# Joining the convolution and the scan of a MetaFormer layer in one block, with a shorter warm-up, a new last unit and new instruction orders

## The chip, the cores and the metric

One core of one Trainium2 chip. The metric is device time in microseconds (us) for one execution of the whole kernel, median of several runs. Engines: TensorE (PE: matmuls and transposes; PEld is its weight load), VectorE (DVE), ScalarE (ACT), GpSimd (POOL), and SyncE (SP), which here issues all DMAs.

## The reference

The input x is 16 images of 128 channels by 64 x 64. In short:

```
v   = LayerNorm over channels of x, clipped to [-1, 1], rounded to 8 bits, times 0.6
fv  = v + 0.1 * v^3                                # per element, after padding by 1
o_i = conv3x3(fv, g_pos[i] - g_neg[i])             # i = 0, 1, 2
c   = adc(o_2) + 4*adc(o_0) + 2*adc(o_1) + adc(o_2)   # adc: scale, round, clip
x1  = x + c * output_factor + bias
t   = tokens of x1: [16, 4096, 128]
wx  = LayerNorm over channels of t, times W^T
wx  = BatchNorm of wx over all 65536 tokens, gamma, beta
y_n = sigmoid(wx_n + y_{n-1} V^T)                  # 4096 steps in sequence, y_{-1} = 0
out = t + y, back as [16, 128, 64, 64]
```

## The kernel before

**First phase, the convolution.** The work comes in 32 units, two to an image; a unit is two slabs (h = 0, 1) of 1024 positions. The 3x3 convolution is done by a short transform along rows: each of the three weight sets needs six components (m0 to m5), and each component nine matmuls of 512 columns, because data and weights are split into high and low halves of 16 bits. So a unit has 18 components, 162 matmuls. Around them the functions of the other engines are, in order:

- `stats_x`, `means_x` (DVE), `std_x` (ACT), `reciprocal_x` (DVE), `normalise` (ACT, eight activations), `dac` (DVE), `transpose_q` (PE), `square` (ACT), `cubic` (DVE): from x to the row buffer `wide`.
- `rows_apart`, `pair_34`, `pair_05` (POOL), with `thirds`, `doubles`, `fourfolds` (ACT) and `inner_rows`, `pair_12` (DVE) for the first units; from a certain unit on (`FIRST`) all of it is POOL's `transform`. Then `high` (ACT) and `low` (POOL) split the result in two halves.
- `m1` ... `m5` on PE, with copies of the banks by ACT (`copy_m1`, `copy_m3`, `copy_sum`), combinations by DVE (`difference_12`, `write_w0`, ...), and rounding by ACT (`round_y0`, `round_y12`, `round_y3`). A later component of the same pair of banks waits for the rounding of an earlier one.
- `adc_clip`, `sum_1`, `sum_2` (DVE), `scale_out` (ACT, L805), `residual` (POOL, L539, adds x): this is t.
- For each quarter (h, t) of a unit's t: `transpose_t` (PE), `stats_t`, `means_t` (DVE), `std_t` (ACT), `reciprocal_t` (DVE), `times_w` (PE), `w_normalise` (ACT), `transpose_w` (PE), `copy_wx` (ACT), `bn_tile` (DVE, statistics for the batch norm). The banks are one each: `transpose_t` and `transpose_w` share `tw_bank`, `times_w` has `wt_bank`.

t and wx are stored to scratch in device memory. The order of each engine's calls is written out by hand: a list for units 0 to 3, a loop of five turns over four units each (`step`, units 4 to 23), and a list for units 24 to 31. Before the first component can start, the weights g must be loaded, differenced (POOL, `difference`), and scaled by a power of two taken from their largest value: `largest` (DVE) gives it per partition, `largest_of_all` (POOL, L454) over partitions by `partition_all_reduce`; `scales`, `sum_taps`, `weights_high` (ACT) and `weights_low` (DVE) follow.

At the end of the first phase DVE aggregates all 128 groups of statistics (L2444), and the scale and shift of the batch norm come from that.

**Second phase, the scan**, in a block of its own. The 4096 steps are cut in 32 chunks of 128, which run side by side as columns; a step is done for four groups of four images: a matmul with V (PE, L3371), scale and add (DVE, L3299), sigmoid (ACT, L3271). The chunks' start values come from a warm-up over the last 16 steps of the chunk before (`WARM` = 2 windows of 8 steps). `set_start` (DVE) copies the end values, shifts them by a chunk and writes them back; PE waits for that. Then 16 windows of 8 steps follow. Loads of wx and t and the stores of out are 2 MB for a window, four slots each for wx and t; POOL adds y to t in two halves of a window (L3254), SP stores the sum, and SP loads the next t into a slot when its store has landed, the next wx when DVE has used the old one. The wx of the last two windows stays on the chip. At the end the scan's last values are compared with the warm-up's (`drift`); if they differ by over 2^-18, 31 further sweeps follow.

Four windows of wx (without the last image) are already loaded late in the first phase (`prefetch`). The rest of a block's DMAs start after the block before has ended:

```
for h in range(2):                                      # end of the first block's SP list
    sp.wait_ge(s[f"t_stored{h}"], 16 * UNITS)
    sp.wait_ge(s[f"wx_stored{h}"], 16 * UNITS)          # L432
...
for what, slab, u, bufs, slot in PREFETCH:              # first of the second block, L3166
    sp.dma_start(windows.chip[bufs][slot][:, IMAGES - 1]...)   # the last image
```

## Time and profile before

| | us |
|---|---|
| median of 3 runs | 1768.06 (1766.72 to 1769.69) |
| profiled execution, own time | 1771.95 |
| its span, first to last instruction | 1770.2 |
| PE busy | 1620.0 (92%) |
| DVE busy | 1383.3 (78%) |
| POOL busy | 1272.4 (72%) |
| ACT busy | 1268.7 (72%) |

Busy shares are averages over stages with different limits: a start without matmuls, the long convolution, the last units, the warm-up and the scan. Each is to be read by itself. In rows of the timeline the columns are start, duration, engine, line, operation, output and inputs, shape, count, and in brackets the idle time of the engine before it and what ended it.

### The profile page before, as it was taken

How to read it: one execution, taken by the hardware profiler on the slowest of the kernel's cores; microseconds unless marked ns; L12 is line 12 of the kernel's file. 1: busy time of each engine (PE TensorE's matmuls, PEld its weight loads, DVE VectorE, ACT ScalarE, POOL GpSimd, SP SyncE). 2: the span in 40 equal slices, each digit the busy share in tenths (PEclk: the TensorE clock that was granted, in tenths of full speed). 3: DMA queues.
4: the chain of work that ended last, by engine and by line, in shares of the span. 5: the costliest groups of instructions: out<-in, count | busy, mean ns of one | idle time of the engine just before them, and what ended most of it. 6: DMA issues, size and time to landing. Idle time of an engine off the chain costs nothing. (4 is left out here: it accounts for less than half of the span.)

```text
span 1770.2 us, 31964 instructions
## 1 busy us (share of the span) xinstructions
PE 1620.0 (92%) x8898; PEld 958.4 (54%) x8898; DVE 1383.3 (78%) x4036; ACT 1268.7 (72%) x2850; POOL 1272.4 (72%) x902
## 2 busy tenths in 40 slices
PE   0299989999999999999999999999999998699974
PEld 0044545555555555555555555555555555588764
DVE  7799987787878787878787878887977656688864
ACT  4477877777777777777777777767775555599874
POOL 4756988787888787878787878886969311058657
PEclk9999999999999999999999999999999999699987
DMA  3022332322333233222323223222222223989998
GB/s 143 12 74 70 108 108 96 96 98 95 99 101 100 95 98 96 96 97 96 96 96 98 96 96 96 96 84 96 96 72 72 72 92 114 364 335 419 429 411 332
DMA packets 94981, 240.68 MB, mean 136 GB/s; under 512 B 5712, under 2 KB 72016, under 8 KB 88400
## 3 DMA queue, kind: packets, MB, share of 16 engines
q1 hardware_dynamic: 94800, 238.57, 37.7%
q8 instruction: 76, 1.25, 0.3%
q14 instruction: 105, 0.86, 0.2%
HBM read 137.89 MB, written 100.66 MB: 135 GB/s over the span
## 5 line engine op out<-in xcount | busy, mean ns | idle before, releaser
L2514 PE MATMUL bank<-arena,Uh 128*128 128x512 f16 x1728 | 546.0, 384 | 36.3 <-POOL arena L536 30.1
L2514 PE MATMUL bank<-H,Uh 128*128 128x512 f16 x864 | 332.3, 385 | 2.0 <-DVE bank L1593 1.1
L2514 PE MATMUL bank<-H,Ul 128*128 128x512 f16 x864 | 332.1, 384 | 0.0
L2514 PE MATMUL bank<-arena,Ul 128*128 128x512 f16 x864 | 332.1, 384 | 0.0
L2514 PE MATMUL bank<-L,Uh 128*128 128x512 f16 x864 | 332.1, 384 | 0.0
L2514 PEld LDWEIGHTS bank<-arena,Uh 128*128 128x128 f16 x1728 | 169.4, 98 | 234.1 <-issue 35.0
L722 ACT ACTIVATE arena<-arena,nm_x,rk_x 128x128 int16<-128x128 f32 x512 | 203.9, 485 | 47.0 <-DVE nm_x L1544 40.0
L3371 PE MATMUL zp<-y_w,vt 128*128 128x128 f32 x1152 | 202.6, 327 | 29.6 <-ACT y_w L3271 17.2
L3254 POOL TENSOR_TENSOR arena<-arena,y_w 128x2048 f32<-128x2048 f32 x32 | 144.9, 4542 | 113.9 <-ACT y_w L3271 113.9
L542 POOL TENSOR_TENSOR arena<-arena 128x1024 f32<-128x1024 f32 x64 | 152.3, 2380 | 98.3 <-ACT arena L812 98.3
L3271 ACT ACTIVATE y_w<-z,shift 128x128 f32<-128x128 f32 x576 | 192.7, 396 | 33.5 <-DVE z L3299 16.0
L3371 PEld LDWEIGHTS zp<-y_w,vt 128*128 128x128 f32 x1152 | 177.4, 201 | 55.0 <-ACT y_w L3271 30.3
L1650 DVE BATCH_NORM_STATS2 st_t<-bank 128x6 f32<-128x128 f32 x512 | 113.5, 284 | 117.7 <-PE bank L2486 115.6
L536 POOL TENSOR_TENSOR L<-arena,H 128x448 f16<-128x448 f32 (+1 forms) x96 | 118.6, 1247 | 108.8 <-ACT H L763 108.6
L536 POOL TENSOR_TENSOR arena<-arena 128x448 f16<-128x448 f32 (+1 forms) x96 | 118.1, 1245 | 94.7 <-ACT arena L763 94.7
L825 ACT ACTIVATE arena<-bank,rs_t 128x128 f32<-128x128 f32 x512 | 145.3, 370 | 36.1 <-issue 26.2
L3299 DVE SCALAR_TENSOR_TENSOR z<-arena,scale,zp 128x128 f32<-128x128 f32 x384 | 121.0, 347 | 29.6 <-PE zp L3371 11.2
L2495 PE MATMUL bank<-wct,arena 128*128 128x128 f32 x1024 | 139.1, 280 | 4.9 <-ACT arena L825 4.9
L2514 PEld LDWEIGHTS bank<-L,Uh 128*128 128x128 f16 x864 | 84.7, 98 | 106.4 <-issue 1.1
L2495 PEld LDWEIGHTS bank<-wct,arena 128*128 128x128 f32 x1024 | 132.5, 196 | 16.9 <-issue 6.5
L498 POOL TENSOR_TENSOR arena<-arena 128x896 f32<-128x896 f32 (+1 forms) x56 | 133.5, 2384 | 5.1 <-DVE arena L1560 5.1
L2514 PEld LDWEIGHTS bank<-H,Uh 128*128 128x128 f16 x864 | 84.8, 98 | 90.7 <-DVE bank L1593 1.9
(118 smaller groups left out, 3251.1 us busy)
## 6 DMA issues: line engine op xcount, KB each, us to landing
arena<-in_x_tok SPq DMA_DIRECT2D x64, 512.0 KB, 3.4
arena<-in_x SPq DMA_DIRECT2D x64, 512.0 KB, 5.1
t_scratch<-arena SPq DMA_DIRECT2D x64, 512.0 KB, 3.8
wx_scratch<-arena SPq DMA_DIRECT2D x64, 512.0 KB, 3.1
arena<-t_scratch SPq DMA_DIRECT2D x16, 2048.0 KB, 14.9
out<-arena SPq DMA_DIRECT2D x16, 2048.0 KB, 17.9
wx_w<-wx_scratch SPq DMA_DIRECT2D x6, 2048.0 KB, 18.3
arena<-wx_scratch SPq DMA_DIRECT2D x6, 2048.0 KB, 14.9
```

What stands on the lines that cost most here:

```text
L498: nc.gpsimd.tensor_tensor(D[:, 0:n * 4 * K], wide[:, first + 2 * K:first + 2 * K + n * 4 * K], wide[:, first:first + n * 4 * K], ALU.subtr ...
L536: nc.gpsimd.tensor_tensor(L[u.image][there], F[here], H[u.image][there], ALU.subtract)\
L542: nc.gpsimd.tensor_tensor(t_buf[:, h, :], t_buf[:, h, :], x_buf[:, h, :], ALU.add)\
L722: last = nc.scalar.activation(q[:, tile_cols(k)], x_tok_buf[:, h, tile_cols(k)], ACT.Identity, bias=nm_x[:, h, k:k + 1], scale=rk_x[:, h, ...
L825: last = nc.scalar.activation(wn[:, t, k, :], wt_bank[:, tile_cols(k)], ACT.Copy, scale=rs_t[:, 2 * h + t, k:k + 1])
L1650: last = nc.vector.bn_stats(st_t[:, 2 * h + t, k, :], tw_bank[:, tile_cols(k)])
L2495: last = nc.tensor.matmul(wt_bank[:, tile_cols(k)], t_cols(h, t, k), wct[:, :], start=True, stop=True)
L2514: ins = nc.tensor.matmul(by_k(bank[u.pair(k)][:, :]), weights[:, c, g, tap, :], data, start=first and n == 0, stop=n == 3 * TAPS - 1, skip ...
L3254: last = nc.gpsimd.tensor_tensor(tt, tt, yy, ALU.add)
L3271: nc.scalar.activation(y_w[:, slot, g * GI:(g + 1) * GI, jj, :], z[:, g, jj % 2, :, :], ACT.Sigmoid, bias=shift[:, 0:1]).then_inc(y_ready[ ...
L3299: nc.vector.scalar_tensor_tensor(out=z[:, g, jj % 2, :, :], in0=wx[:, g * GI:(g + 1) * GI, jj, :], scalar=scale[:, 0:1], in1=cols(zp[g][jj ...
L3371: nc.tensor.matmul(cols(zp[g][jj % 2]), vt[:, :], prev_y(slot, jj, g), start=True, stop=True)\
```

## The change

1. **Start.** `partition_all_reduce` of the weights' maximum is replaced by a reduction on DVE, a PE matmul with the identity that lays the 128 maxima in one row, a reduction and the bit mask on one partition, and a PE matmul with a row of ones that spreads the result. The x tokens of unit 1 are loaded into a buffer of their own, early. Only the border rows of `wide` are zeroed. Unit 3 goes through POOL's `transform` instead of the shared functions (`FIRST` 4 to 3).
2. **Orders.** The lists of all engines for the first and last units, and the loop's `step` on every engine, are new.
3. **Last units.** Units 30 and 31 transpose t into `ln_bank`; unit 31 has `bank_c` for half of its `times_w`. Unit 31's t is made by DVE (`finish`), POOL having added the bias to x before. All of unit 30's t work on PE now stands ahead of the last components of unit 31.
4. **Batch norm.** The statistics of units 0 to 29 are aggregated early (`aggregate_most`); at the end 8 groups are aggregated and combined with them.
5. **One block.** The scan's code follows in the same block. Six windows of wx and the first of t are loaded ahead of the end; the last image of the two kept windows comes from the chip's buffer instead of device memory. The memory for this is shared with H1, L1, Uh and Ul.
6. **Scan.** 12 warm-up steps; no copy back of the start values: at a chunk's first step PE reads them shifted, with a second matmul for chunk 0. POOL keeps the copy for the test. In the last window POOL adds six steps, DVE the last two by groups, and out is stored in two halves. The test's maximum over partitions goes through PE.

```diff
+    def largest_in_rows():
+        dve.wait_ge(s["gmax_ready"], TAPS)
+        nc.vector.tensor_reduce(gall[:, :], gmax[:, :], AX.X, ALU.max).then_inc(s["gall_ready"], 1)
+    def largest_to_row():
+        pe.wait_ge(s["gall_ready"], 1)
+        nc.tensor.matmul(wt_bank[0:1, CH:2 * CH], gall[:, 0:1], ident[:, :], start=True, stop=True)
...
+    def finish(u, h):
+        dve.wait_ge(s["sum2_done"], u.count(2, h + 1))
+        dve.wait_ge(s["x_biased"], h + 1)
...
+        nc.vector.scalar_tensor_tensor(out=t_buf[:, h, :], in0=y_slab(0, h), scalar=so_col[:, 0:1],
+                                       in1=x_buf[:, h, :], op0=ALU.mult, op1=ALU.add).then_inc(s["t_ready"], 1)
...
+    def t_bank(u):
+        return ln_bank if u.i is None and u.n >= UNITS - 2 else tw_bank
...
     # DVE, start
     means_x(Unit(0), 0)
+    reciprocal_x(Unit(0), 0)
     stats_x(Unit(0), 1)
-    half_ident()
-    reciprocal_x(Unit(0), 0)
...
     # POOL, start
     difference(0)
+    rows_apart(Unit(0), 0)
     difference(1)
+    pair_34(Unit(0), 0)
     difference(2)
...
     # ACT, loop step (new order, from copy_wx on)
+    copy_wx(U.at(-3), 1, 1)
+    std_x(U.at(4), 0)
+    round_y0(U.at(-1), 2)
     high(U.at(2), 0, "34")
+    high(U.at(2), 0, "05")
     high(U.at(2), 0, "12")
+    normalise(U.at(4), 0)
+    std_t(U.at(-2), 0, 1)
     copy_m3(U, 0)
+    copy_sum(U, 0)
+    std_t(U.at(-2), 1, 0)
+    round_y12(U.at(-1), 2)
     round_y3(U.at(-1), 2)
...
     # PE, loop step
     transpose_w(U.at(-3), 1, 1)
+    m5(U.at(-1), 2)
+    m2(U, 0)
+    m3(U, 0)
     times_w(U.at(-2), 0, 0)
+    m1(U, 1)
     m4(U, 0)
+    m3(U, 1)
...
     # DVE, end of the first phase
+    scan.begin(dve)                     # two memsets, one of the scan's start values
...
-    nc.vector.bn_aggr(mean_var[:, :], bn_sums[:, :, :]...)
+    nc.vector.bn_aggr(mean_last[:, :], bn_sums[:, MOST:2 * SLABS, :]...)
+    # then six small operations: gap, spread, mean, variance
...
     # SP, end of the first phase
+    prefetch(0) ... prefetch(3)         # after store_wx(Unit(29), 1)
...
+    prefetch(4), prefetch(5)            # wait for the last components; after store_wx(Unit(30), 1)
+    prefetch(6)                         # t, after store_t(Unit(31), 1)
+    scan.last_kept(sp)                  # two copies from wx_buf, after store_wx(Unit(31), 1)
...
-    for n in range(WARM):
-        window(n, n * WIN)
+    for n, first, n0 in WARM_UP:        # 4 steps of the first window, 8 of the second
+        window(n, n0, first)
...
-    nc.vector.tensor_copy(ends[:, :, :], last_y).then_inc(ends_copied, 1)
-    dve.wait_ge(ends_copied, v + 1)
-    nc.vector.tensor_copy(last_y[:, :, 1:K], ends[:, :, 0:K - 1])
-    nc.vector.memset(last_y[:, :, 0:1], 0.0).then_inc(start_ready, 1)
...
+    # PE, first step of a chunk
+    nc.tensor.matmul(zz[:, :, 0], vt[:, :], zero_col[:, :], start=True, stop=True)
+    nc.tensor.matmul(zz[:, :, 1:K], vt[:, :], yy[:, :, 0:K - 1], start=True, stop=True)
...
+    # DVE, last window, per group
+    tt = t_w[RING - 1][:, imgs, LATE, :]
+    nc.vector.tensor_tensor(tt, tt, y_w[:, (RING - 1) % 2, imgs, LATE, :], ALU.add).then_inc(added_late, 1)
```

## Rows read from the trace of the kernel before

**Rows 1.** Windows: us, busy of PE, PEld, DVE, ACT, POOL, PEclk, DMA, GB/s

```profile
0.00:79.20 79.20, 4.63 (x34) 3.60 (x34) 60.28 (x138) 33.86 (x67) 47.04 (x46) 1.00 0.24 86
200.00:250.00 50.00, 43.85 (x232) 22.83 (x230) 44.97 (x138) 39.43 (x89) 45.33 (x36) 0.93 0.35 117
400.00:800.00 400.00, 397.69 (x2206) 219.93 (x2205) 314.49 (x961) 296.26 (x633) 327.09 (x255) 1.00 0.30 96
1490.00:1531.00 41.00, 21.06 (x104) 18.04 (x101) 18.67 (x64) 16.52 (x42) 4.71 (x2) 0.62 0.77 280
1568.00:1749.30 181.30, 163.97 (x945) 143.12 (x944) 147.94 (x472) 156.62 (x472) 130.97 (x30) 0.93 0.99 409
```

**Rows 2.** Timeline of the start, up to the first component's matmul

```profile
10.47 3.55 DVE L1541 RECIPROCAL rs_x<-sd_x 128x8 f32<-128x8 f32 x1
...
14.48 3.18 ACT L722 ACTIVATE arena<-arena,nm_x,rk_x 128x128 int16<-128x128 f32 x8 [6.24 <-DVE nm_x L1544]
...
46.30 0.38 POOL L456 PARTITION_ALL_REDUCE gall<-gmax  x1 [6.02 <-ACT arena L741]
...
50.26 1.42 DVE L1514 SCALAR_TENSOR_TENSOR Ul<-arena,g_scale,Uh 128x1152 f16<-128x1152 f32 x1
54.01 0.78 POOL L475 TENSOR_TENSOR arena<-arena 128x288 f32<-128x288 f32 x1 [7.32 <-issue]
...
69.50 5.26 DVE L1514 SCALAR_TENSOR_TENSOR Ul<-arena,g_scale,Uh 128x1152 f16<-128x1152 f32 x2 [1.22 <-ACT Uh L710]
71.20 2.35 POOL L536 TENSOR_TENSOR arena<-arena 128x576 f16<-128x576 f32 x1
...
79.27 0.59 PE L2514 MATMUL bank<-arena,Uh 128*128 128x512 f16 x1 [29.03 <-POOL arena L536]
```

**Rows 3.** Timeline near the last components: a component's first matmul, the next one's, two others

```profile
1482.89 0.38 PE L2514 MATMUL bank<-H,Uh 128*128 128x512 f16 x1
...
1484.88 0.38 PE L2514 MATMUL bank<-H,Uh 128*128 128x512 f16 x1
...
1489.73 0.60 PE L2502 MATMUL bank<-ident,arena 128*128 128x128 f32 x4
...
1490.17 1.06 PE L2495 MATMUL bank<-wct,arena 128*128 128x128 f32 x8
```

**Rows 4.** Timeline from the last rounding to the batch norm's scale

```profile
1489.93 0.69 ACT L795 ACTIVATE arena<-bank,cs_col 128x512 int16<-128x512 f32 x1 [0.79 <-PE bank L2514]
...
1493.42 1.24 ACT L812 ACTIVATE arena<-arena,bias_col,so_col 128x1024 f32<-128x1024 int16 x1 [0.97 <-DVE arena L1645]
...
1494.74 2.35 POOL L542 TENSOR_TENSOR arena<-arena 128x1024 f32<-128x1024 f32 x1 [32.73 <-ACT arena L812]
...
1496.46 1.08 PE L2502 MATMUL bank<-ident,arena 128*128 128x128 f32 x4 [2.30 <-ACT arena L825]
...
1519.44 0.60 ACT L834 ACTIVATE arena<-bank 128x512 f32<-128x512 f32 x1 [1.22 <-PE bank L2502]
...
1520.80 3.62 DVE L2444 BATCH_NORM_AGGREGATE mean_var<-bn_sums 128x2 f32<-128x768 f32 x1
...
1524.98 0.16 DVE L2449 TENSOR_TENSOR scale<-gamma_col,dev 128x1 f32<-128x1 f32 x1
```

**Rows 5.** SP's wait from 1440 to 1531: us, times, longest

```profile
SPq L432 <- DMA wx_scratch<-arena: 7.3, 1, 7.3
```

**Rows 6.** Timeline: first sigmoids of the warm-up and of the scan

```profile
1531.07 1.28 ACT L3271 ACTIVATE y_w<-z,shift 128x128 f32<-128x128 f32 x4 [4.81 <-DVE z L3299]
...
1556.19 1.17 ACT L3271 ACTIVATE y_w<-z,shift 128x128 f32<-128x128 f32 x3 [2.67 <-DVE z L3299]
```

**Rows 7.** Chain of waits in order of time, a stretch of the scan: start, us, what

```profile
1554.89 38.51 PE zp L3371 x216
```

**Rows 8.** Timeline of the end: POOL's last four additions

```profile
1740.29 18.39 POOL L3254 TENSOR_TENSOR arena<-arena,y_w 128x2048 f32<-128x2048 f32 x4 [0.98 <-ACT y_w L3271]
```

**Rows 9.** SP's waits from 1555 on, the last one

```profile
SPq L3224 <- DMA out<-arena: 7.5, 1, 7.5
```

More of the change, by code:

```diff
@@ new lines, in _ @@
+            round_y12(Unit(28), 2)
+            copy_wx(Unit(27), 1, 0)
+            w_normalise(Unit(27), 1, 1)
+            round_y0(Unit(28), 1)
+            high(Unit(31), 0, "34")
+            high(Unit(31), 0, "12")
+            round_y0(Unit(28), 2)
+            copy_wx(Unit(27), 1, 1)
+            high(Unit(31), 0, "05")
+            round_y3(Unit(28), 2)
+            copy_m1(Unit(29), 0)
+            scale_out(Unit(28), 0)
+            scale_out(Unit(28), 1)
+            copy_m3(Unit(29), 0)
@@ new lines, in _ @@
+            copy_sum(Unit(29), 2)
+            std_t(Unit(28), 1, 1)
+            round_y3(Unit(29), 1)
+            w_normalise(Unit(28), 1, 1)
+            copy_wx(Unit(28), 0, 1)
+            copy_m1(Unit(30), 0)
+            copy_wx(Unit(28), 1, 0)
+            copy_wx(Unit(28), 1, 1)
+            copy_m3(Unit(30), 0)
+            round_y0(Unit(29), 2)
+            round_y12(Unit(29), 2)
+            round_y3(Unit(29), 2)
+            copy_sum(Unit(30), 0)
+            scale_out(Unit(29), 0)
```

2847 lines of the change are left out of this document (1450 added, 1397 removed).

## The prediction

> **What bounds the kernel now.** I read first the busy shares in slices of the page, then the windows by stage [rows 1], then the timeline of each stage whose windows show PE not full, and last the chain of waits and SP's own waits.
>
> The kernel is five stages with five limits. Up to 79.2 us PE has 4.6 us of work: the weights and the first image's transforms are prepared by DVE (60 us busy) and POOL (47) [rows 1], and the first component starts at 79.27, released by POOL's `low` [rows 2]. From there to 1490 PE is the limit: in 400 to 800 it is busy for 397.7 of 400 us [rows 1], so new orders in the loop can give at most some 3 us over its 20 units; there is more to win or lose only before 250, where 200 to 250 holds 6.2 us without PE work and a granted clock of 0.93 [rows 1]. From 1490 to 1531 PE is half idle at a mean granted clock of 0.62 [rows 1]; here a chain of small steps through PE, DVE and ACT for the last units' t sets the time, and its transposes run at 1.08 us for four [rows 4] against 0.60 before [rows 3], the lower of the clock's two levels (1.2 and 2.4 GHz), after PE had waited. Then come the batch norm's last sums and the warm-up, up to the scan's first sigmoid at 1556.19 [rows 6]. From 1568 to 1749 the DMA queues are busy for 0.99 of the time at 409 GB/s while PE, DVE and ACT all have gaps [rows 1]: the scan is held by its transfers. Profiled span 1770.2 us, own time 1771.95 us, 3.9 us above the median of the runs.
>
> **The change part by part.**
>
> *Start.* The reduction over partitions shows 0.38 us, but POOL is empty for 6.02 us ahead of it and 7.32 us behind it [rows 2]; from 40.28 to 54.01 it does nothing else, 13.7 us, and POOL's work is what releases PE at 79.27. The replacement costs a few operations of at most 0.2 us on DVE and PE. That is not all gain. When both run, a `weights_low` takes 2.6 us (two in 5.26) instead of 1.42 and POOL's `low` 2.35 [rows 2]: they exclude each other. In POOL's empty stretch DVE ran five such operations by its list (three sums of taps, one inner rows, one `weights_low`), at most 5 x 1.42 = 7.1 us that it must now share. 13.7 - 7.1 = 6.6 is left. `half_ident` moves behind `reciprocal_x`, whose 3.55 us [rows 2] kept the first `normalise` waiting 6.24 us; POOL begins with the weights anyway, so I give this 1.4 of the 6.24. The second g load moves behind half a megabyte of x tokens, 1.3 us at 409 GB/s, against which the smaller memset stands. Bounds: 0 (all shared, and work done before the first matmul that stood behind it) and 13.7 + 6.24 = 19.9. I take **8**, near the lower end because rows 2 show the sharing.
>
> The Trainium skill, SBUF — State Buffer, section Who interferes with whom, says that a DVE instruction with two inputs in SBUF and a GpSimd one that reads SBUF block each other for the whole instruction. By it the whole of both lists would be serial, and the removal would give next to nothing; the trace's 2.6 and 2.35 us agree with it for these pairs. It is the second rival below.
>
> *Loop and lists.* Unit 3 on POOL costs POOL more, DVE and ACT less; POOL is full there (45 of 50 us in 200 to 250 [rows 1]). Bounds of all new orders: a gain of 3 + 6 = 9 where PE is idle now, and a loss without a natural limit, the first rival. I take 0: PE is full in the rows, and it does the same work.
>
> *Moved PE work.* Two `times_w` (1.06) and four sets of transposes (0.60) [rows 3] of unit 30, which ran after the last component, now run ahead of it: 2 x 1.06 + 4 x 0.60 = 4.5 us, **a loss**.
>
> *Last unit.* Before, from the end of the last component (the rounding starts at 1489.93) to the end of the last `copy_wx` (1519.44 + 0.60 = 1520.04) are 30.1 us [rows 4]. t of the first slab was ready at 1494.74 + 2.35 = 1497.1, 7.2 us after; `scale_out` began 3.5 us after. `finish` replaces 1.24 and 2.35 and both handovers. Its cost is not in the trace: below, nothing shorter than a `times_w`-sized 1.06, above a `weights_low` of 1.42 for 1152 elements [rows 2]; by the element 1.42 x 1024/1152 = 1.26. So t at about 4.7 and 6.0. POOL's bias addition lies under the last components. Then PE has per quarter two transposes and a `times_w`: 2 x 1.08 + 2 x 1.06 = 4.3 at the lower level, 17.1 for four, and the last copy: 4.7 + 17.1 + 0.6 + handovers = 23.5. At the upper level half of the 17.1 goes, but a quarter's own chain stays: I bound it by 18.5. PE stands still for over 4 us before, as it does now before it slows, so I take 22.5: **7.6 gained**, 6.5 to 11.6.
>
> *From the last copy to the scan.* Before: 1520.04 to 1556.19 [rows 4, 6], 36.15 us. The first sigmoid came 11.0 us after the copy: a 3.62 us aggregation [rows 4], and SP's wait of 7.3 us for the last store [rows 5], behind which the loads of the last image stand. Now 8 groups are aggregated: 3.62 x 48/768 = 0.23 by the element, bounded by the 0.16 of a small operation and 3.62 [rows 4]; I take 0.3. Ahead of it go statistics and the memsets of the start (1.3), behind it some four links of 0.16 and a handover more than before, then the same root, scale and shift, and the table load on ACT. The last image comes from the chip without a wait for the store. First sigmoid at 4.5. A step takes 38.51/27 = 1.43 us (216 matmul records, eight to a step) [rows 7]; 12 are 17.1. The shift of the start values is a second matmul per group, 0.1. 4.5 + 17.1 + 0.1 = 21.7, **14.4 gained**; 10 if the table load or the copies come late, 16 if the aggregation's links overlap. Three windows of t still have to come (6.3 MB, 15 us at 409 GB/s), but POOL needs the first of them a window later.
>
> *Scan.* From its first window on both kernels move 38 transfers of 2 MB (16 out, 12 t, 10 wx), the first when the first wx slot is free. At 0.99 busy [rows 1] nothing in it gets shorter, and the three windows loaded in advance buy nothing more: before, they had arrived by then too. The whole stage only moves forward.
>
> *End.* POOL's four last additions take 18.39, 4.6 each, back to back [rows 8], then SP waits 7.5 us for the store [rows 9]. Now POOL's last piece is 2 of 4 steps, 2.3, then DVE adds four parts of 256 columns, some 0.4 each by 1.42 for 1152, and the first half of the store starts two parts earlier: 0.7 + 0.8 plus half a microsecond of handover, **2 gained**; 0 to 5. The reduction that tests the drift costs nothing as long as this store lands later.
>
> Sum: 8 + 7.6 + 14.4 + 2 - 4.5 = 27.5. Against the profiled time 1771.95 - 27.5 = 1744.5; against the median 1768.06 - 27.5 = **1740**.
>
> **The rivals.** *The loop waits.* In the new ACT step a `normalise` of 3.18 us [rows 2] stands between `copy_wx` and `copy_m3`, `copy_sum`, `round_y12`, `round_y3`; on that last rounding PE's m3(U, 1) waits. ACT from there: four copies of 0.6 and three `high` of about that, two roundings of 0.69 [rows 4], one of double size, 3.18: about 10.3. PE between the same points: five components of 1.99 (1482.89 to 1484.88) and a `times_w` of 1.06 [rows 3], 11. So little slack that a late `high` would show in each unit. For: that sum. Against: ACT has gaps ahead of it. From 27.5/20 = 1.4 us per unit on the kernel gets slower than before; at 2 us it is 1740 + 40 = 1780.
>
> *The start gives nothing*, because DVE and POOL are serial or units 2 to 5 are not ready for an earlier PE: 1740 + 8 = 1748.
>
> *All goes well*: PE stays at the upper level in the last unit (4 more), the start gives 14 (6 more), the 200 to 250 gap closes (4): 1726.
>
> *The test of the warm-up fails* with 12 steps and 31 sweeps of some 200 us follow: over 6 ms. The sigmoid's slope is at most 1/4 and V is orthogonal, so the error after 12 steps is below 5.7 x 4^-12, about 3e-7, under 2^-18 = 3.8e-6: under 1 in 100.
>
> **Chances and range.** Forecast 0.53 (1733 to 1745), start gives nothing 0.22, all goes well 0.17, the loop waits 0.08, of which 0.05 end slower. 0.2% is 3.5 us, about what a measurement of this kernel tells from none. Range 1723 to 1756: it takes in both neighbours with their unknown costs and cuts into the loop's case. Faster 0.93, same 0.02, slower 0.05.
>
> **What would show it.** The first component's matmul near 71 instead of 79.3; in the loop PE busy for over 397 of 400 us, or not; from the last rounding of unit 31 to the last `copy_wx` some 22 us; from there 4.5 to the first sigmoid and 22 to the scan's first step; from that step to the last POOL addition the same 200 us, DMA at 0.99. It is wrong if PE has gaps that recur in each unit, if the first sigmoid still waits for a DMA, or if the scan's stage changes its length.

## The result and the profile after

The changed kernel takes 1757.04 us (median of 5 runs, 1754.35 to 1759.66), the kernel before on the same chip 1768.27 (1766.72 to 1769.69): ratio 0.9935, 95% interval 0.9923 to 0.9947, faster by 0.65%. Forecast were 1740 and a range to 1756; of 27.5 us forecast, 11.2 came. The profiled execution has a span of 1753.2 us and an own time of 1755.01.

The windows of the changed kernel by stage, with the columns of [rows 1]:

```profile
0.00:73.30 73.30, 6.05 (x38) 4.17 (x38) 60.46 (x126) 37.91 (x71) 52.77 (x49) 1.00 0.25 93
200.00:250.00 50.00, 46.92 (x270) 26.24 (x269) 45.36 (x130) 42.25 (x95) 48.13 (x39) 1.00 0.40 126
400.00:800.00 400.00, 396.24 (x2191) 219.48 (x2190) 329.51 (x959) 295.43 (x636) 344.60 (x254) 1.00 0.29 96
1493.00:1534.00 41.00, 29.76 (x167) 26.58 (x167) 30.18 (x107) 26.01 (x76) 0.00 (x0) 0.79 0.95 364
1555.00:1740.00 185.00, 157.50 (x901) 137.30 (x900) 142.46 (x453) 150.80 (x453) 129.71 (x30) 0.92 0.97 399
```

Against [rows 1], PE in the loop (400 to 800) has gone from 397.7 to 396.2 us busy, the stretch after the last component from a granted clock of 0.62 to 0.79, and the scan's transfers from 409 to 399 GB/s at a share of 0.97 in place of 0.99. The timeline of the changed kernel, at the places that [rows 2, 4, 6, 8] show of before:

```profile
8.95 3.18 ACT L764 ACTIVATE arena<-arena,nm_x,rk_x 128x128 int16<-128x128 f32 x8 [0.67 <-DVE nm_x L1588]
...
73.40 16.80 PE L2618 MATMUL bank<-arena,side 128*128 128x512 f16 x64 [28.49 <-DVE side L1558]
...
1495.41 2.47 DVE L1698 SCALAR_TENSOR_TENSOR arena<-arena,so_col 128x1024 f32<-128x1024 int16 x2
...
1496.74 1.12 PE L2587 MATMUL bank<-ident,arena 128*128 128x128 f32 x4 [4.09 <-DVE arena L1698]
...
1503.20 0.63 PE L2587 MATMUL bank<-ident,arena 128*128 128x128 f32 x4 [1.07 <-DVE st_t L1704]
...
1511.03 0.60 ACT L876 ACTIVATE arena<-bank 128x512 f32<-128x512 f32 x1 [0.81 <-PE bank L2606]
...
1512.83 0.37 DVE L2512 BATCH_NORM_AGGREGATE mean_last<-bn_sums 128x2 f32<-128x48 f32 x1
...
1516.13 1.12 DVE L3442 SCALAR_TENSOR_TENSOR z<-arena,scale,bank 128x128 f32<-128x128 f32 x4 [0.98 <-DMA arena<-arena]
...
1516.57 1.28 ACT L3409 ACTIVATE side<-z,shift 128x128 f32<-128x128 f32 x4 [0.69 <-DVE z L3442]
...
1534.47 1.65 ACT L3409 ACTIVATE side<-z,shift 128x128 f32<-128x128 f32 x4 [0.23 <-DVE z L3442]
...
1584.42 1.12 DVE L3442 SCALAR_TENSOR_TENSOR z<-arena,scale,bank 128x128 f32<-128x128 f32 x4 [6.43 <-issue]
1589.15 1.12 DVE L3442 SCALAR_TENSOR_TENSOR z<-arena,scale,bank 128x128 f32<-128x128 f32 x4 [1.86 <-issue]
1637.25 1.12 DVE L3442 SCALAR_TENSOR_TENSOR z<-arena,scale,bank 128x128 f32<-128x128 f32 x4 [5.85 <-issue]
1642.25 1.12 DVE L3442 SCALAR_TENSOR_TENSOR z<-arena,scale,bank 128x128 f32<-128x128 f32 x4 [2.13 <-issue]
...
1723.85 15.80 POOL L3387 TENSOR_TENSOR arena<-arena,side 128x2048 f32<-128x2048 f32 x4 [0.68 <-ACT side L3409]
```

One execution can mislead here: the first profile of before was 3.7 us above its median. Both kernels were profiled a second time (`before_again`, `after_again` below), and the stages, from landmark to landmark, are:

| stage | before, two profiles | after, two profiles | mean change | forecast |
|---|---|---|---|---|
| to the first component | 79.27, 78.70 | 73.40, 74.05 | -5.3 | -8 |
| from there to the last rounding | 1410.7, 1409.0 | 1419.3, 1419.5 | **+9.6** | +4.5 |
| to the end of the last `copy_wx` | 30.1, 27.1 | 18.9, 18.9 | -9.6 | -7.6 |
| to the scan's first sigmoid | 36.2, 39.5 | 22.8, 23.2 | -14.8 | -14.4 |
| to the end of the last POOL addition | 202.5, 200.2 | 205.2, 207.2 | **+4.8** | 0 |
| to the end of the span | 11.5, 11.6 | 13.6, 13.4 | +2.0 | -2 |
| sum | | | -13.4 | -27.5 |

The two stages that PE and the transfers were to fill without change, the convolution and the scan, have got longer. (The scan's stage ends with POOL's last addition, a shorter piece in the changed kernel: in `end_old`, which has the end of before, the stage takes 209.6 us, so like for like it is some 8 us longer.) In the scan the four rows of DVE with 5.9 to 6.4 and 1.9 to 2.1 us ahead of them say "issue": DVE waited for nothing that the profile shows. Both pairs stand where DVE's loop over rounds turns back. The view of the loop's line (L3459), narrowed to the first of these places, has the branch at 1577.7 and the loop's first instruction at 1584.1:

```profile
L3459 DVEq COMPARE_BRANCH  x1: 63/63/63, 1577.7 to 1577.7; - x1
...
L3459 DVEq FUSED_REGOPS  x1: 80/80/80, 1584.1 to 1584.1; - x1
```

In the kernel before, the same loop (L3329) turns in 0.3 us, at 1600.4 and at 1644.6; the first of these turns:

```profile
L3329 DVEq COMPARE_BRANCH  x1: 74/74/74, 1600.4 to 1600.4; - x1
L3329 DVEq FUSED_REGOPS  x1: 80/80/80, 1600.7 to 1600.7; - x1
```

That is what the experiments start from.

### The profile page after: what moved, and what is told of

Its sections match the earlier page's. It is cut to its first block, busy times and chain, and to the rows that moved or that the text cites. A ratio compares the mean times of both kernels' runs of the same rounds, so it can differ in the third digit from the quotient of the medians.

```text
span 1753.2 us, 31772 instructions
## 1 busy us (share of the span) xinstructions
PE 1612.4 (92%) x8880; PEld 952.9 (54%) x8880; DVE 1416.5 (81%) x4029; ACT 1256.1 (72%) x2826; POOL 1320.5 (75%) x914
## 4 chain that ended last, share of the span: by engine, by line
PE 83%; issue 6%; DVE 5%; ACT 3%; POOL 2%; DMA 0%; DVEq 0%; ACTq 0%; SPq 0%; POOLq 0%
PE bank L2618 60%; PE bank L3510 9%; PE bank L2599 6%; PE bank L2587 3%; PE bank L2606 3%; PE bank L2568 1%; ACT arena L764 1%; DVE st_x L1569 1%; POOL arena L3387 1%; DVE arena L1679 0%; DVE nm_x L1588 0%; ACT side L3409 0%; POOL arena L504 0%; DVE st_t L1704 0%; POOL arena L575 0%
## 5 line engine op out<-in xcount | busy, mean ns | idle before, releaser
L2618 PE MATMUL bank<-arena,side 128*128 128x512 f16 x2592 | 601.5, 385 | 38.4 <-DVE side L1558 28.5
L2618 PE MATMUL bank<-side 128*128 128x512 f16 x2592 | 598.1, 383 | 4.3 <-ACT arena L831 3.1
L2618 PEld LDWEIGHTS bank<-arena,side 128*128 128x128 f16 x2592 | 252.4, 98 | 324.6 <-issue 37.6
L2618 PEld LDWEIGHTS bank<-side 128*128 128x128 f16 x2592 | 252.2, 98 | 284.5 <-ACT arena L831 3.6
L3510 PE MATMUL bank<-side,vt 128*128 128x128 f32 x1112 | 195.8, 327 | 26.1 <-ACT side L3409 23.6
L3409 ACT ACTIVATE side<-z,shift 128x128 f32<-128x128 f32 x560 | 187.7, 395 | 31.9 <-DVE z L3442 19.3
L3510 PEld LDWEIGHTS bank<-side,vt 128*128 128x128 f32 x1112 | 171.1, 200 | 50.8 <-ACT side L3409 33.6
L3387 POOL TENSOR_TENSOR arena<-arena,side 128x2048 f32<-128x2048 f32 (+1 forms) x32 | 142.5, 4464 | 62.1 <-ACT side L3409 47.2
L575 POOL TENSOR_TENSOR side<-arena,side 128x448 f16<-128x448 f32 (+1 forms) x96 | 122.7, 1303 | 61.0 <-ACT side L805 60.9
L3442 DVE SCALAR_TENSOR_TENSOR z<-arena,scale,bank 128x128 f32<-128x128 f32 x368 | 116.4, 347 | 38.0 <-issue 16.3
## 6 DMA issues: line engine op xcount, KB each, us to landing
out<-arena SPq DMA_DIRECT2D x15, 2048.0 KB, 19.4
```

The lines of the kernel that those rows point to most:

```text
L575: nc.gpsimd.tensor_tensor(L[u.image][there], F[here], H[u.image][there], ALU.subtract)\
L2618: ins = nc.tensor.matmul(by_k(bank[u.pair(k)][:, :]), weights[:, c, g, tap, :], data, start=first and n == 0, stop=n == 3 * TAPS - 1, skip ...
L3387: last = nc.gpsimd.tensor_tensor(tt, tt, yy, ALU.add)
L3409: nc.scalar.activation(y_w[:, slot, g * GI:(g + 1) * GI, jj, :], z[:, g, jj % 2, :, :], ACT.Sigmoid, bias=shift[:, 0:1]).then_inc(y_ready[ ...
L3442: nc.vector.scalar_tensor_tensor(out=z[:, g, jj % 2, :, :], in0=wx[:, g * GI:(g + 1) * GI, jj, :], scalar=scale[:, 0:1], in1=cols(zp[g][jj ...
L3510: nc.tensor.matmul(cols(zp[g][jj % 2]), vt[:, :], prev_y(slot, jj, g), start=True, stop=True)\
```

## Experiments

Each ratio is to the kernel before, run on the same chip beside it; where it is missing there was one run.

### The spread, and how long the warm-up should be

`after_again` and `before_again` are the two kernels unchanged.

> The changed kernel once more, for how far its own stages move from one execution to the next. Theory A (the phase boundary and the last unit gave what their rows say, and the spread of some 5 us sits in the scan, whose transfers land 4.9 us apart at best and have holes that differ from run to run): the first component's matmul, the last copy of wx and the scan's first sigmoid lie within 1 us of 73.4, 1511.6 and 1534.5, and the length from that sigmoid to the last addition on POOL is another than 205.2 us, by up to 5. Rival B (the spread sits in the convolution, at its start or in waits of PE): the first sigmoid itself moves by more than 2 us, and the scan's length stays within 1 us of 205.2.

> The kernel before once more, under a profile. Its profiled execution was 3.9 us above its median. Theory A: first component at 79.3, first sigmoid of the scan at 1556.2, both within 1 us, and the difference lies in the scan, whose length of 202.5 us comes out other, nearer to 199. Rival B: the first sigmoid comes 2 us or more earlier than 1556.2 and the scan keeps its 202.5.

Measured: 1757.7 us (1755.4 to 1759.8), ratio 0.9943 (0.9928 to 0.9958); `before_again` took 1767.8 us in its one run. First sigmoid of the scan at 1535.7 and 1554.25, scan 207.2 and 200.2. Neither theory alone: in the kernel before both the first sigmoid (1.9 us) and the scan (2.3) moved; in the changed one both by 1 to 2. The profile's "issue" rows are there again, 6.57 and 1.86, 5.92 and 1.92.

`warm16`:

```diff
-        WARM_STEPS = 12
+        WARM_STEPS = 16
```

> The changed kernel with 16 warm-up steps in place of 12, all else as it is. Theory A (the scan is a fixed length of transfers that begins when the first wx slot is free, one window after the scan's first sigmoid, so a later first sigmoid moves the end by as much): slower than the changed kernel by 4 x 1.43 = 5.7 us, 4.5 to 7. Rival (the transfers loaded ahead or a fixed rate of the queue give part of it back): slower by 2 us or less.

Measured: 1753.47 us, ratio 0.9917 (0.9902 to 0.9931): **faster** than the changed kernel (`after_again`, on the same chip) by 4 us with four steps more; the intervals of the two ratios overlap by 0.0003, and the stages show it clearly. Both theories fall. The warm-up took its 5.7 us more (28.6 from the last copy to the scan's first sigmoid in place of 22.8), but the scan took 199.7 us in place of 205 to 207, and its DVE shows no "issue" row at the turns. The loop is the same, instruction for instruction, 291 of them. What differs is where it lies: counted in the built programs, 2481 instructions of DVE precede it in the changed kernel, 2513 with 16 steps, 2520 in the kernel before.

`half_first`:

```diff
-                        z_used(v, r, u)
-                        load_wx(r + 1, u)
+                        z_used(v, r, u, WIN // 2)
+                        load_wx_half(r + 1, u, 0)
+                        z_used(v, r, u)
+                        load_wx_half(r + 1, u, 1)        # for u == 0 alone
```

> The changed kernel, but the wx windows of the first of the four slots are loaded in two halves of four steps, the first half as soon as the first four steps of the old window are used. Theory A (the end is set by when the first transfer of the scan can start, then by the transfers one after the other): the first of them starts 5.5 us earlier, and the kernel is faster by 2 to 5 us. Rival 1 (the scan is set by the handover from store to load of t on SP, or by POOL): within 1 us of the changed kernel. Rival 2 (the halves go out in pieces of 512 bytes and cost the queue more time than whole windows of 16 KB a partition): slower by 1 to 6 us.

Measured: 1760.97 us, ratio 0.9964 (0.9953 to 0.9976), slower than `after_again` by 3.3 us, with intervals that overlap in part; the scan took 210.2. The sign is rival 2's. That the pieces of 512 bytes are the reason was not tried by itself, and DVE's code waits are in this kernel too.

### The place of DVE's scan loop

`pad32` puts 32 instructions that do nothing ahead of the loop, in gaps of DVE:

```diff
+            def idle_waits(n):
+                for _ in range(2 * n):              # two waits make one instruction
+                    dve.wait_ge(s["kf_ready"], 1)   # long since true
...
+            idle_waits(16)
             bn_tile(Unit(29), 0, 0)
...
+            idle_waits(16)
             difference_12(Unit(31), 0)
```

> The changed kernel with 32 idle instructions (waits that are already met) in DVE's list, 16 each ahead of two operations of units 29 and 31 before which DVE stood empty for 2.4 and 2.8 us. Nothing else differs, but DVE's code of the scan's loop begins 32 instructions later, at place 2513 of its stream, where the version with 16 warm-up steps has it (there the loop's two turns back took 0.30 and 0.28 us; in the changed kernel, at place 2481, they took 6.38 and 5.80 us). Theory C (the two turns back of DVE's loop wait for code, depending on where the loop lies in the stream, and that costs the scan some 8 to 10 us): turns back of 0.3 us, scan from first sigmoid to last POOL addition 196 us in place of 205, total 1757.5 - 9.5 = 1748, 1746 to 1751. By the Trainium skill, Runtime: NRT & Kernel Launch, section Instruction fetch mechanics, an engine's code store holds two blocks of 256 instructions and a taken branch to a block outside them waits for a transfer; a loop of 291 instructions touches two blocks or three by its place. Rival (the 16-step version was faster because a later start suits the transfers; the turn back is a symptom): within 2 us of the changed kernel, whatever the turns back show.

Measured: **1747.8 us** (1745.9 to 1749.8), ratio 0.9891 (0.9876 to 0.9906). The scan takes 196.5 us. The same two views of this kernel, the loop's line (here L3466) and the timeline behind the turn:

```profile
L3466 DVEq COMPARE_BRANCH  x1: 63/63/63, 1579.7 to 1579.7; - x1
L3466 DVEq FUSED_REGOPS  x1: 80/80/80, 1580.0 to 1580.0; - x1
```

```profile
1580.35 1.12 DVE L3449 SCALAR_TENSOR_TENSOR z<-arena,scale,bank 128x128 f32<-128x128 f32 x4 [0.36 <-PE bank L3517]
...
1624.30 1.12 DVE L3449 SCALAR_TENSOR_TENSOR z<-arena,scale,bank 128x128 f32<-128x128 f32 x4 [0.37 <-PE bank L3517]
```

Branch to first instruction is 0.3 us in place of 6.4, and DVE waits for PE as in any other step. Theory C holds in size and in place: the scan's stage loses 9.7 us by these waits (206.2, the mean of the changed kernel's two profiles, against 196.5).

That DVE waits there for its own code is shown by the queues that carry instructions. The two kernels differ in DVE's list alone; in the scan, the windows 1555 to 1740 of the changed kernel and 1555 to 1733 of `pad32`, one of these queues has 16 packets, then 6 (packets, MB, share):

```profile
q14 instruction: 16, 0.13, 0.2%
```

```profile
q14 instruction: 6, 0.05, 0.1%
```

It has 16 as well in the scan of the two kernels that follow, 6 in that of `warm16` and 7 in that of the kernel before.

`pad256` and `before_pad217` move the loop of the changed kernel and of the kernel before to place 2737 = 2481 + 256.

> The changed kernel with 256 idle instructions in DVE's list, spread over units 25 to 31, so that the scan's loop begins at place 2737 in place of 2481. The idle instructions themselves may hold PE up by some us; the reading is DVE's turn back. Theory C with a period of 256 instructions: the turns back take about 6 us again, and the scan's stage is near 205 us. Rival (any shift helps, or the period is another): turns back of 0.3 us and a stage near 196.

> The kernel before with 217 idle instructions in DVE's list over units 25 to 31: its scan loop begins at place 2737 in place of 2520, the same place modulo 256 as in the changed kernel. Theory C: the two turns back, 0.31 and 0.28 us before, take about 6 us, and the scan's stage from first sigmoid to last POOL addition, 202.5 us before (200 in its second profile), gets 5 to 10 us longer. Rival (the stall belongs to the single block, not to the place): 0.3 us and the same stage.

Measured: 1758.7 us with a scan of 206.7, and 1775.0 us with a scan of 208.4 (1767.6 for the kernel before beside it). The timelines of DVE, first of `pad256`, then of `before_pad217`:

```profile
1586.18 1.12 DVE L3467 SCALAR_TENSOR_TENSOR z<-arena,scale,bank 128x128 f32<-128x128 f32 x4 [6.50 <-issue]
...
1638.95 1.12 DVE L3467 SCALAR_TENSOR_TENSOR z<-arena,scale,bank 128x128 f32<-128x128 f32 x4 [5.78 <-issue]
```

```profile
1603.49 1.12 DVE L3323 SCALAR_TENSOR_TENSOR z<-arena,scale,zp 128x128 f32<-128x128 f32 x4 [6.26 <-issue]
...
1657.08 1.12 DVE L3323 SCALAR_TENSOR_TENSOR z<-arena,scale,zp 128x128 f32<-128x128 f32 x4 [6.17 <-issue]
```

So not any shift helps: 256 instructions further on the wait is back. And it is not the single block: the old kernel catches the same wait, and some 7 us in its one run, when its loop is put there. The Trainium skill, Runtime: NRT & Kernel Launch, section Instruction fetch mechanics, has a code store of two blocks of 256 instructions and a wait when a taken branch leaves them; a loop of 291 touches two blocks or three, by its place. The traces agree with it, by the second stop. Counted in the trace, which shows 3 to 5 instructions fewer than the programs have, the loop starts at instruction 2478 of DVE in the changed kernel, 2734 in `pad256` and 2732 in `before_pad217`, and the second stop falls 17, 17 and 19 instructions on: at 2495, 2751 and 2751. With block borders there, 256 apart, the loop lies in three blocks in these kernels, and in two in `pad32` and `warm16` (2510) and in the kernel before (2515).

`pad_lean`, on `pad32`, leaves three quarters of 15 stores out:

> The kernel with 32 idle instructions, but each of the first 15 stores of out writes only a quarter of its window (four of 16 images), so three quarters of out are left out there: 23.6 MB less. Theory A (the scan's stage is held by its transfers, 38 of 2 MB one behind the other): it gets shorter by 15 us or more, to the 176 to 182 us that 16 windows of 11 us take, and PE runs without stops. Rival (PE, ACT and the turn of POOL hold it): under 5 us shorter.

Measured: 1726.0 us, scan 177.8 us, 18.7 less. The windows of the scan, first of `pad32`, then of `pad_lean`:

```profile
1555.00:1733.00 178.00, 159.01 (x912) 139.15 (x911) 144.17 (x459) 153.03 (x459) 131.56 (x30) 0.94 1.00 417
```

```profile
1555.00:1713.00 158.00, 155.48 (x911) 134.61 (x910) 141.50 (x457) 149.04 (x458) 131.00 (x30) 1.00 0.80 327
```

With a DMA share of 1.00 PE stands idle for 19 us of 178; with 0.80 for 2.5 of 158. The scan is held by its transfers, as forecast, once DVE's code waits are gone.

### The end

`end_old`, and `pad_end_old` on `pad32`:

```diff
-                    for first, end in ((0, WIN // 2), (WIN // 2, WIN - 2 if last_window else WIN)):
+                    for first, end in ((0, WIN // 2), (WIN // 2, WIN)):
...
-                store_last(v)           # and DVE's four additions
+                store(v, ROUNDS - 1, RING - 1)
```

> The changed kernel with the end of before: POOL adds all eight steps of the last window, DVE none, and the last window is stored in one piece. Theory A (the last four stores of 2 MB follow one another at 4.9 us each in a queue that is full, so POOL's earlier end buys nothing): within 1 us of the changed kernel. Theory of the prediction: slower by 2 us, up to 5.

> The kernel with 32 idle instructions, with the end of before: POOL adds all eight steps of the last window, one store. The same change on the changed kernel gave 1760.2 us, with an interval that did not tell 0 from 5. Theory A (the queue of the last stores is full, POOL's end buys nothing): within 1 us of 1747.8. Theory of the prediction: 2 us slower, up to 5.

Measured: 1760.18 us, ratio 0.9958 (0.9944 to 0.9971); and 1747.78, ratio 0.9884 (0.9868 to 0.9901), against 1747.8 and 0.9891 with the new end. The second pair, without the code waits, says that the new end buys nothing. SP's waits at the end, first of `pad32`, then of `pad_end_old`:

```profile
SPq L3360 <- DMA out<-arena: 6.4, 1, 6.4
SPq L3361 <- DMA out<-arena: 2.4, 1, 2.4
```

```profile
SPq L3359 <- DMA out<-arena: 7.8, 1, 7.8
```

The two halves are issued earlier, but they land 8.8 us later in place of 7.8: the DMA share of `pad32` is 0.98 from 1730 to 1740, with the 2 MB stores of the windows before them. POOL's 2.6 us come back as SP's wait: from the scan's first sigmoid to the end of the span are 208.9 us with the new end and 209.1 with the old.

### The start and the loop

`pad_reduce` puts the reduction over partitions back on POOL:

```diff
+            largest_of_all()
             pair_34(Unit(0), 1)
...
-            largest_in_rows()
-            power_of_two()
-            largest_to_row()
-            spread()
```

> The kernel with idle instructions (40, so that the loop lies at place 2519), and in the start the reduction over partitions by partition_all_reduce on POOL again, at the place that it had among POOL's calls before; the rows, the two small matmuls and the bit mask on one partition are out. Everything else is the changed kernel. Theory A (the replacement is what brings the first component from 79 to 74 us): first component at 78.5 to 80.5, total 3 to 6 us above the kernel with idle instructions, 1751 to 1754. Rival (POOL's empty stretch only moves work that DVE and POOL then share, the gain is from the order): first component within 1.5 us of 74.5, total within 1.5 us.

Measured: 1751.9 us, ratio 0.9910 (0.9893 to 0.9926), so the replacement is worth some 4 us in all, as theory A has it; the two intervals overlap, the stages show it. The way there is another. The first component started at 82.15, later than theory A's 78.5 to 80.5, and 7.4 us later than in `pad32`:

```profile
82.15 8.06 PE L2632 MATMUL bank<-arena,side 128*128 128x512 f16 x27 [37.94 <-DVE side L1572]
```

From there to the last component, whose last matmul starts at 1498.59, were 1416.4 us in place of 1419.0; the 1412.7 that the expectation of `pad_early`, below, gives is not what the trace shows. The last rounding, for the stages:

```profile
1499.02 0.69 ACT L843 ACTIVATE arena<-bank,cs_col 128x512 int16<-128x512 f32 x1 [1.30 <-PE bank L2632]
```

PE's waits from 300 to 1488 us, first of the changed kernel, then of `pad_reduce` (engine, line and releaser, us in total, times, longest):

```profile
PE bank L2618 <- ACT arena L810: 3.9, 3, 2.2
PE bank L2606 <- DVE st_t L1704: 3.6, 4, 1.1
PE bank L2599 <- ACT arena L867: 1.4, 1, 1.4
PE bank L2618 <- issue: 1.2, 3, 0.7
```

```profile
PE bank L2632 <- ACT arena L816: 2.9, 2, 2.2
PE bank L2632 <- issue: 1.6, 4, 0.5
PE bank L2613 <- ACT arena L873: 1.4, 1, 1.4
PE bank L2632 <- ACT arena L821: 0.3, 1, 0.3
```

The wait that is gone is the one that came once per turn of the first phase's loop, on DVE. That loop has 630 instructions on DVE; it lay at place 716, in `pad_reduce` at 714, and its turns took 3.6 to 3.8 us, in `pad_reduce` 2.8 to 3.0. `pad_early` tests the place by itself: the 32 idle instructions of `pad32`, but 24 at the very start and 8 ahead of the first `reciprocal_x`.

> The changed kernel with 32 idle instructions in DVE's list again, but all of them ahead of the first phase's loop, in two places at 1 and 7 us where DVE waits anyway (24 and 8). The scan's loop lies at place 2513, as in the version with the idle instructions late, the first phase's loop at 748 in place of 716. Theory E (with the reduction on POOL again the convolution from first to last component took 1412.7 us in place of 1419.0, because DVE's turn back of the first loop took 2.9 us in place of 3.7 and PE did not wait 1.1 us at each turn; what differs is the place of the loop, 714 there): the turn back falls to 3 us or less and the convolution's length by 3 us or more, total 1744 to 1745.5. Rival (the place of this loop, longer than 512 instructions at 630, makes no difference; the late start itself gave the loop its slack): turn back 3.6 to 3.8 us, total within 1 us of 1747.8.

Measured: **1745.48 us**, ratio 0.9876 (0.9859 to 0.9893). The convolution took 1414.3 us, 4.7 less, with the first component at 74.54. The first turn on DVE, in the view of the loop's line (L268), first of the changed kernel, then of `pad_early`:

```profile
L268 DVEq COMPARE_BRANCH  x1: 63/63/63, 420.4 to 420.4; - x1
...
L268 DVEq FUSED_REGOPS  x1: 70/70/70, 424.1 to 424.1; - x1
```

```profile
L268 DVEq COMPARE_BRANCH  x1: 72/72/72, 420.8 to 420.8; - x1
...
L268 DVEq FUSED_REGOPS  x1: 70/70/70, 423.7 to 423.7; - x1
```

2.8 to 2.9 us in place of 3.6 to 3.8 at each of four turns, and PE's wait on DVE at the turn is gone. Theory E holds, though the 6.3 us that it started from were 2.6: this loop waits at every turn, and by its place a little more or less. The kernel before has the wait too: its loop, 638 instructions, turned in 2.9 to 3.0 us, and PE did not wait for DVE there. The median is within the interval of `pad32`; the convolution took 1415.9 and 1414.6 us in the two later versions with the same place, so the gain is 3 to 5 us. Why place 716 costs 0.8 us more than 714 and 748 stays open.

`lists_fix` swaps two pairs in DVE's list on `pad32`:

```diff
             difference_34(Unit(25), 1)
+            difference_12(Unit(25), 1)
             reciprocal_x(Unit(29), 1)
             stats_x(Unit(30), 0)
-            difference_12(Unit(25), 1)
```

(the other puts `difference_12(Unit(26), 1)` ahead of `adc_clip(Unit(26), 0)`)

> The kernel with the 32 idle instructions, and in DVE's list two swaps: difference_12 of unit 25 (set 1) ahead of reciprocal_x of unit 29, and difference_12 of unit 26 (set 1) ahead of adc_clip of unit 26. Theory D (what the new lists lost against before between 1100 and 1300 us are two waits of PE, 2.2 and 1.0 us, for a copy on ACT that waits for difference_12; that stands behind reciprocal_x, whose operations on 8 columns took 2.04 and 2.39 us while POOL ran, and behind adc_clip, which waits for ACT): both waits go, faster than the kernel with idle instructions by 2 to 3.2 us, 1744.6 to 1746. Rival (PE waits there for something else next, or gives it back at the next handover): under 1 us.

Measured: 1748.84 us, ratio 0.9888 (0.9871 to 0.9904), no gain: the rival. The 2.2 us wait moved from the copy to the transposes of t, where `pad32` had 0.2 us:

```profile
PE bank L2594 <- DVE st_t L1709: 2.9, 3, 2.3
```

`late_reduce` has the new start, and a `partition_all_reduce` of an unused column at the end of POOL's list.

> The changed kernel with one more partition_all_reduce of an unused column at the very end of POOL's list, after the last addition; the start is the new one. Theory F (in before POOL stood empty for 8.84 us ahead of its first affine_select because the program holds a partition_all_reduce anywhere, so that dropping it is worth more than the 13.7 us round its call): POOL stands empty for 8 to 9 us at its start again. Rival (the stop at the start came from something else that the change removed): the affine_select starts at 1.3 us as in the changed kernel.

Measured: 1757.5 us. The stop at the start is there again, and is worth nothing:

```profile
10.19 0.28 POOL L482 TENSOR_SCALAR_AFFINE_SELECT ident<-ident 128x128 f32<-128x128 f32 x1 [9.11 <-issue]
```

The first component still started at 74.28. But theory F's "anywhere" falls by `pad_reduce`, which holds a `partition_all_reduce` too, at 44.40, and has no stop:

```profile
1.58 0.29 POOL L482 TENSOR_SCALAR_AFFINE_SELECT ident<-ident 128x128 f32<-128x128 f32 x1 [0.50 <-POOL cen L480]
```

The kernel before has two of these calls, one in the start and one behind the last addition. What goes with the stop is the one at the end; the reason is not shown.

### The last unit and the warm-up's first step

`pad_one_bank`, on `pad32`, has unit 31 transpose t into `tw_bank` again, with the waits that this needs.

> The kernel with 32 idle instructions, but unit 31 transposes t into the bank that transpose_w uses too, as before, so that each of the two waits for the other's readers. Theory A (the last unit gained 11.2 us where 7.6 were forecast because the transposes of t run ahead in a bank of their own and PE is at the upper level of its clock again after a third of the stage): last copy of wx 3 to 6 us later than 18.95 us after the last component, total as much later, 1751 to 1754. Rival (the handover of t by DVE and the order of PE give it, the bank little): last copy within 1 us, total within 1 us.

Measured: 1748.41 us, ratio 0.9887 (0.9871 to 0.9904). The last copy came 2.4 us later (21.8 from the components' last matmul in place of 19.4), but the first sigmoid of the scan only 0.8: something else held the warm-up. For the last copy that is less than theory A's 3 to 6 us and more than the rival's 1; the total is the rival's. `pad_hold` keeps PE busy ahead of unit 31's transposes:

```diff
+            hold_clock(24)                       # identity times identity
             transpose_t(Unit(31), 0, 0)
```

> The kernel with 32 idle instructions late, and 24 matmuls of the identity with itself on PE, behind the last component of unit 31 and ahead of its first transpose of t, in the 4.1 us in which PE stands still; their result is not used. Theory A (after that stop the first transposes, 1.12 us for four, run at the lower level of the clock until 1503, and the last unit would be shorter at the upper one): granted clock 1.0 in that stretch, transposes at 0.6 us, last copy 1 to 3 us earlier, total 1745 to 1747. Rival (the quarter's own chain through DVE and ACT sets the stage, PE's clock does not): within 1 us of 1747.8.

Measured: 1747.83 us, ratio 0.9889 (0.9872 to 0.9907). The windows of 1496 to 1504, first of `pad32`, then of `pad_hold`, and DVE's first step of the warm-up in `pad_hold`:

```profile
1496.00:1504.00 8.00, 5.38 (x24) 4.98 (x24) 4.99 (x15) 0.30 (x1) 0.00 (x0) 0.57 0.96 391
```

```profile
1496.00:1504.00 8.00, 6.34 (x56) 5.93 (x55) 6.05 (x24) 1.62 (x6) 0.00 (x0) 1.00 1.01 416
```

```profile
1517.90 1.12 DVE L3450 SCALAR_TENSOR_TENSOR z<-arena,scale,bank 128x128 f32<-128x128 f32 x4 [3.23 <-DMA arena<-arena]
```

The clock is at its upper level (1.00 in place of 0.57), and the last copy 1.4 us earlier; the wait for the copies of the kept images grew from 1.45 to 3.23 us and took it all. So the forecast of theory A holds for the stage and fails for the total. These copies stood on SP's queue behind 1.9 MB of t. `early_kept` (on `pad_early`) moves that load, `early_kept_hold` adds the matmuls:

```diff
-            prefetch(6)
             store_wx(Unit(31), 0)
             store_wx(Unit(31), 1)
             scan.last_kept(sp)
+            prefetch(6)
```

> The kernel with the idle instructions early (1745.5 us), and on SP the load of the first window of t, 1.9 MB, behind the two copies of the kept images, of 0.13 MB, instead of ahead of them. Theory G (the warm-up's first step on DVE waits for those copies, 1.0 to 1.5 us in the versions without the extra matmuls and 3.2 us with them, because 1.9 MB of t stand ahead of them in the queue): the wait falls below 0.5 us, total faster by 1 to 1.5 us, 1744 to 1744.5. Rival (the copies land no earlier, or t now arrives too late for POOL): within 0.5 us or slower.

> The same with the 24 matmuls ahead of unit 31's transposes, which keep PE at the upper level of its clock. Theory G: now the 1.4 us that the last unit gains by them reaches the scan: first sigmoid of the warm-up about 5 us behind the last copy of wx in place of 7.2, total faster than the kernel with idle instructions early by 2.5 to 4.5 us, 1741 to 1743. Rival (the scan's transfers take it back): within 1 us of 1745.5.

Measured: 1743.67 us, ratio 0.9869 (0.9852 to 0.9885), and **1741.57 us** (1738.7 to 1744.8), ratio 0.9864 (0.9847 to 0.9880). DVE's first step now waits for PE, in the timeline of `early_kept_hold`:

```profile
1512.49 7.50 DVE L3451 SCALAR_TENSOR_TENSOR z<-arena,scale,bank 128x128 f32<-128x128 f32 x20 [0.76 <-PE bank L3519]
```

The first sigmoid of the warm-up follows the last copy by 4.2 us in both, in place of 5.1 in `pad_early` and 7.2 in `pad_hold`. The last version is 1.36% faster than the kernel before, twice what the change brought. Each of the two last steps is within the interval of the one before; their stages show them, the medians alone do not.

## Why the prediction missed

**Scan, "the whole stage only moves forward": the step that failed.** The reasoning on the transfers holds (`pad_lean`), but it left out that DVE can wait for its own code where its loop turns, and put this at nothing. The new lists and the four dropped steps put DVE's loop where each of its two turns waits 6 us for code and some 2 us more a little later; with the loop elsewhere and everything else equal the stage takes 196.5 us in place of 206.2, and the kernel 1747.8. The stage is then 4 to 6 us shorter than before's 200.2 and 202.5; 2.7 of that is POOL's shorter last piece (`pad_end_old`, 199.2), the rest is not settled. A stage that changes its length was one of the prediction's own signs of being wrong.

**Loop and lists, "I take 0"** failed by some 5 us, in the main for the same reason. From the first component to the last, PE's busy time grew from 1393.4 to 1397.6 us (means of two profiles each): the 4.5 us of moved work were sized rightly. Its idle time grew from 16.4 to 21.7 us, and in `pad_early`, with nothing but the loop's place changed, it is 18.2. So some 3.5 of the 5.3 us are the first loop's turns, which the new lists leave no slack for. The waits between 1100 and 1300 grew by 2.5 us, which `lists_fix` moved and did not remove; the other gaps together shrank a little. The rival of waits that recur had the place right (a loop, once per turn) and the mechanism wrong: no late `high`, and not in each unit but once in four.

**Start, 8**: 5.3 at the first component, 2.7 too many. The replacement was sized about rightly, 7.4 us (`pad_reduce` against `pad32`) against 13.7 - 7.1 = 6.6, but its two terms were not: POOL's empty time from its first `difference` to the first component fell by 9.5 us (15.6 to 6.1), and sharing with DVE cost some 2 (busy for 49.7 us, against 47.7 for the same calls and the reduction). What failed in this term is work moved ahead of the first component, which the prediction has in its bound 0 and not in its sum: against the kernel before, three more of POOL's calls (two `low`, one `pair_05`) stand there, and POOL is busy for 50.0 us in place of 42.6. Its empty time fell from 20.5 to 6.1 us, and the first `difference` came 1.7 us later, of which 1.3 had been set against the smaller memset. For the earlier `ident` no gain shows: one that came 9 us later left the first component where it was (`late_reduce`).

**Last unit, 7.6**: 9.6. The two profiles of before have 30.1 and 27.1 us here, but 66.3 and 66.6 together with the next stage, so how the gain splits between the two stages is uncertain, its sum is not. `finish` came as sized (both halves ready 5.2 us after the last rounding, against 6.0). PE stood still for 4.09 us and its transposes then ran at 1.12 us, as forecast (before, the same happened behind a stop of 2.30 [rows 4]), but it came back to the upper level of its clock, at 1503 of 1492.7 to 1511.6; the lower bound of 18.5 for the stage was the better value (18.9). The own bank is worth 2.4 us there.

**From the last copy to the scan, 14.4**: 14.8; the aggregation of 8 groups took 0.37 us (0.3 taken), the first sigmoid came at 4.9 (4.5), 12 steps took 17.9. The first step did wait for a DMA, 0.98 us for the copies of the kept images, which was another of the signs of being wrong; `early_kept` removes that wait.

**End, 2**: 0. I had POOL as the limit of the end; the queue of the last stores is, with a share of 0.98 until 1740 in `pad32`.

**The median.** The sum was made against a profile that lay 3.9 us above its median, and taken off the median. The second pair of profiles shows which part of it was chance: the sum of the stages is -13.4 with both, -17.0 with the first alone.

## What to carry to other kernels

When a change adds or drops instructions ahead of a loop, look at the loop's turn on every engine: an idle row with "issue" as its releaser, at the first instruction behind the branch, can be a wait for code. More packets in the queues that carry instructions speak for it, and a few idle instructions in a gap ahead of the loop test it and may remove it. A stage that is held by its transfers is not therefore safe from such waits, since the handovers that start the transfers come later too: here the DMA share fell from 1.00 to 0.97. And where a stage before a transfer-bound one gets shorter, look first at which small transfer stands behind a large one in the queue.

## What the runs showed of the hardware

- A loop's turn on DVE took 0.3 us or 5.7 to 6.6 us, with a second stop of some 2 us 17 to 19 instructions later, by nothing but the number of instructions ahead of it: places 2481, 2737 slow, 2513, 2520 quick, for 291 instructions. With the slow places one queue moved 16 packets of instructions in the scan, with the quick ones 5 to 7. A loop of 630 took 2.8 to 3.1 or 3.5 to 3.9 us. The places where it changes were not searched for.
- A program with a `partition_all_reduce` at the end of POOL's list (the kernel before, `late_reduce`) had POOL stand for 8.7 to 9.3 us at its start; with one in the start alone (`pad_reduce`, 1.58) or none (1.32), its first `affine_select` ran at once. Round the call itself POOL stood empty for 6.0 and 7.3 us in the kernel before, 6.2 and 7.1 in `pad_reduce`.
- Operations of DVE on 8 columns can take over 2 us: in `pad32` two of `reciprocal_x`, at 1203.71 and 1205.67, took 2.04 and 2.39 and ended within 0.03 us of two of POOL's of 2.35, so that even the smallest operation paid nearly the whole of the other engine's. The Trainium skill, SBUF — State Buffer, section Who interferes with whom, says that a DVE instruction with two inputs in SBUF contends with a GpSimd instruction that reads SBUF; the second of the two rows agrees with it, the first has one input.
